# Three orders in a two-network graph kernel: a second-layer group at the head of a stage, the second network's maxima, and its statistics

### Which function is being tuned?

```python
# network 0: three layers, each
scores = leaky_relu(x @ w_i + (x @ w_j)^T + b, 0.2), masked by adj + eye
h  = layernorm(x + softmax(scores) @ x) * g1 + beta1
x  = layernorm(h + gelu(h @ W1 + b1) @ W2 + b2) * g2 + beta2     # W1 256x1024, W2 1024x256
# network 1: one layer
e  = leaky_relu(f1 + f2^T, 0.2), masked by adj        # f1 = (x W^T) a1, f2 = (x W^T) a2
x  = elu(softmax(e) @ x)
```

### Which lines change?

1. TensorE: the first lagging `ffn2` group of stage k-1 goes in front of `ffn1(k, 0)`; it stood behind it and behind the aggregation of stage k+1.
2. VectorE: in phase 2 the second network's maxima go from step 1, behind the mask and the statistics `st1`, to step 0, in front of the split of GELU 0.
3. VectorE, phase 0: the statistics `st3` of `x1` go from step 5 to step 4; the halves of `ea` (steps 3 and 5) go in front of them and of the input statistics `st0`. The phase 1 block is only listed later.
4. ScalarE, phase 0: the two halves of `ob` go from steps 3 and 5 to steps 4 and 6.
5. GpSimd: the `ln` chains of `st3` and of `st0`, in this order, go in front of the products of stage k-1; they stood behind them, `st0` first.

```diff
--- before.py
+++ after.py
@@ -487,6 +487,8 @@
                     pe.wait_ge(b1_ok, L)
                     pe.wait_ge(uu_ok, 1)
                 for step in range(MF):
+                    if step == 0 and has(it, k - 1):
+                        ffn2(it, k - 1, MF - LAG2)
                     if has(it, k):
                         ffn1(it, k, step)
                     if step == 0 and l1 and phase == 2:
@@ -508,7 +510,7 @@
                             pe.wait_ge(l_low, group(it, q - 1, 2, 2))
                             pe.wait_ge(l_high, group(it, q - 1, 2, 2))
                         aggregate(pts, xs[(k + 1) % SLOTS], agg_ps)
-                    if step < LAG2 and has(it, k - 1):
+                    if 0 < step < LAG2 and has(it, k - 1):
                         ffn2(it, k - 1, MF - LAG2 + step)
                     if step == 1 and has(it, k + 2):
                         if l1 and phase == 2:
@@ -647,8 +649,8 @@
                     if step == 5 and has(it, k - 1):
                         act.wait_ge(ln2_small, stage(it, k - 1, 4, 4))
                         norm(rr, rr, ln2, ACT.Identity).then_inc(n2_ok, 1)
-                    if step in (3, 5) and phase == 0 and has_group(it, q - 1):
-                        half = int(step == 5)
+                    if step in (4, 6) and phase == 0 and has_group(it, q - 1):
+                        half = int(step == 6)
                         act.wait_ge(l_low, group(it, q - 1, 2, half + 1))
                         if half == 0 and (not isinstance(it, int) or it * SLOTS + q - 1 >= 2):
                             act.wait_ge(out_st[(q - 1) % 2], it * (16 * SLOTS // 2) + 16 * ((q - 1) // 2))
@@ -786,6 +788,9 @@
                     if step == 0 and has(it, k + 2):
                         score_half(it, k + 2, 0, q - (phase <= 1))
                         score_half(it, k + 2, 1, q - (phase <= 1))
+                    if step == 0 and l1 and phase == 2:
+                        dve.wait_ge(l_kink, group(it, q, 1, 1))
+                        scores_and_max(lrl, lv, lnmax).then_inc(l_max, 1)
                     if step == 1 and has(it, k + 2) and layer(k + 2) == 0:
                         g = (k + 2) // PER * SLOTS + (k + 2) % PER
                         dve.wait_ge(adj_in, group(it, g, 16, 16))
@@ -799,9 +804,6 @@
                         last.then_inc(y_ok, 1)
                         dve.wait_ge(y_ok, stage(it, k + 1, 2, 1))
                         mean_var(st1, mv1).then_inc(y_ok, 1)
-                    if step == 1 and l1 and phase == 2:
-                        dve.wait_ge(l_kink, group(it, q, 1, 1))
-                        scores_and_max(lrl, lv, lnmax).then_inc(l_max, 1)
                     if step == 1 and l1 and phase == 1:
                         second_half(it, k, q, 0)
                     if step == 2 and has(it, k + 2):
@@ -823,21 +825,6 @@
                         low_part(it, k + 1)
                     if step == 4 and crowded:
                         low_part(it, k + 1)
-                    if step == 3 and l1 and phase == 1:
-                        second_half(it, k, q, 1)
-                        dve.wait_ge(adj1_in, group(it, q, 16, 16))
-                        dve.tensor_scalar(mask1[:], adj1[:], 0.0, None, ALU.is_equal).then_inc(mask1_ok, 1)
-                    if step == 5 and l1 and phase == 0:
-                        dve.wait_ge(x_ok, stage(it, q // SLOTS * PER + 2 * SLOTS + q % SLOTS, 2, 2))
-                        stats(x1[q % SLOTS], st3, 0, GB).then_inc(l_stats, 1)
-                        dve.wait_ge(l_stats, group(it, q, 2, 1))
-                        mean_var(st3, mv3).then_inc(l_stats, 1)
-                    if step == 5 and has(it, k + 4) and layer(k + 4) == 0:
-                        g = (k + 4) // PER * SLOTS + (k + 4) % PER
-                        dve.wait_ge(x_in, group(it, g, 16, 16))
-                        stats(xin, st0, 0, GB).then_inc(p_stats, 1)
-                        dve.wait_ge(p_stats, group(it, g, 2, 1))
-                        mean_var(st0, mv0).then_inc(p_stats, 1)
                     if step in (3, 5) and phase == 0 and has_group(it, q - 1):
                         half = int(step == 5)
                         if half == 0:
@@ -851,6 +838,21 @@
                             last = dve.tensor_scalar(ea[:, b, :], (psT, psG[1])[half][:, b % 2 * D:(b % 2 + 1) * D],
                                                      lrinv[:, b:b + 1], 0.0, ALU.mult, ALU.min)
                         last.then_inc(l_low, 1)
+                    if step == 4 and l1 and phase == 0:
+                        dve.wait_ge(x_ok, stage(it, q // SLOTS * PER + 2 * SLOTS + q % SLOTS, 2, 2))
+                        stats(x1[q % SLOTS], st3, 0, GB).then_inc(l_stats, 1)
+                        dve.wait_ge(l_stats, group(it, q, 2, 1))
+                        mean_var(st3, mv3).then_inc(l_stats, 1)
+                    if step == 5 and has(it, k + 4) and layer(k + 4) == 0:
+                        g = (k + 4) // PER * SLOTS + (k + 4) % PER
+                        dve.wait_ge(x_in, group(it, g, 16, 16))
+                        stats(xin, st0, 0, GB).then_inc(p_stats, 1)
+                        dve.wait_ge(p_stats, group(it, g, 2, 1))
+                        mean_var(st0, mv0).then_inc(p_stats, 1)
+                    if step == 3 and l1 and phase == 1:
+                        second_half(it, k, q, 1)
+                        dve.wait_ge(adj1_in, group(it, q, 16, 16))
+                        dve.tensor_scalar(mask1[:], adj1[:], 0.0, None, ALU.is_equal).then_inc(mask1_ok, 1)
                     if step == 7 and has(it, k + 2):
                         dve.wait_ge(probs, stage(it, k + 2, 1, 1))
                         dve.wait_ge(pt_ps, stage(it, k + 2, 1, 1))
@@ -977,6 +979,15 @@
                     pool.wait_ge(rb_ok, stage(it, k + 1, 2, 1))
                     pool.tensor_tensor(rb[h][:], rb[h][:], rows[:, l, 1:2, :].broadcast_to((P, GB, D)),
                                        ALU.add).then_inc(rb_ok, 1)
+                if l1 and phase == 0:
+                    pool.wait_ge(l_stats, group(it, q, 2, 2))
+                    inverse_std(mv3, ln3, l_small, lambda j: group(it, q, 4, j))
+                if has(it, k + 4) and layer(k + 4) == 0:
+                    g = (k + 4) // PER * SLOTS + (k + 4) % PER
+                    pool.wait_ge(p_stats, group(it, g, 2, 2))
+                    if not isinstance(it, int) or it * SLOTS + g >= 1:
+                        pool.wait_ge(relu_ok, group(it, g, 1, 0))
+                    inverse_std(mv0, ln0, p_small, lambda j: group(it, g, 4, j))
                 if has(it, k - 1):
                     l, s = layer(k - 1), (k - 1) % SLOTS
                     pool.wait_ge(n2_ok, stage(it, k - 1, 1, 1))
@@ -987,15 +998,6 @@
                         g = (k - 1) // PER * SLOTS + s
                         pool.wait_ge(x1_ok, group(it, g, 1, 1))
                         pool.tensor_tensor(x1[s][:], x1[s][:], rr[:], ALU.add).then_inc(x_ok, 1)
-                if has(it, k + 4) and layer(k + 4) == 0:
-                    g = (k + 4) // PER * SLOTS + (k + 4) % PER
-                    pool.wait_ge(p_stats, group(it, g, 2, 2))
-                    if not isinstance(it, int) or it * SLOTS + g >= 1:
-                        pool.wait_ge(relu_ok, group(it, g, 1, 0))
-                    inverse_std(mv0, ln0, p_small, lambda j: group(it, g, 4, j))
-                if l1 and phase == 0:
-                    pool.wait_ge(l_stats, group(it, q, 2, 2))
-                    inverse_std(mv3, ln3, l_small, lambda j: group(it, q, 4, j))
 
             walk(pool, window)
```

### Where does the old version spend its time?

One profiled execution on the slowest core, in us unless ns is written; L12 is line 12 of the kernel. 1 busy time (PEld: TensorE's weight loads), 2 busy tenths in 40 slices (PEclk: granted clock), 3 DMA queues, 4 the chain that ended last, 5 costly groups with the idle time before them and its releaser, 6 DMA issues.

```text
span 2622.9 us, 48209 instructions
## 1 busy us (share of the span) xinstructions
PE 2426.1 (92%) x16007; PEld 1698.9 (65%) x16104; DVE 2071.6 (79%) x7192; ACT 2032.3 (77%) x4202; POOL 1682.2 (64%) x1617
## 2 busy tenths in 40 slices
PE   2799999999899999999999998999999999999962
PEld 2576766666666666666666666766666676666641
DVE  3777788878888888888887788888887888878753
ACT  2577778788787888878787888788887888788753
POOL 2356676567765676667765677656776667666762
PEclk7799999999999999999999999999999999999985
DMA  5111221123211222112221222112221122111211
GB/s 174 33 25 25 65 65 29 25 53 77 53 30 29 49 81 49 30 37 67 63 43 28 53 72 59 29 29 49 69 61 29 37 57 73 33 37 37 54 29 40
DMA packets 299273, 129.89 MB, mean 50 GB/s; under 512 B 210960, under 2 KB 297744, under 8 KB 299024
## 3 DMA queue, kind: packets, MB, share of 16 engines
q1 hardware_dynamic: 299024, 126.81, 20.2%
HBM read 59.66 MB, written 16.78 MB: 29 GB/s over the span
## 4 chain that ended last, share of the span: by engine, by line
PE 48%; ACT 20%; DVE 16%; POOL 9%; issue 5%; SPq 1%; DMA 1%; another core or an unknown queue 0%; POOLq 0%; DVEq 0%; ACTq 0%
PE psY L473 19%; PE psH L459 18%; ACT ghi L593 4%; PE psG L438 4%; DVE nhl L697 3%; ACT psH L593 3%; PE psG L459 2%; ACT rr L571 2%; DVE glo L713 2%; ACT e L585 2%; POOL ln L908 2%; DVE st L685 1%; PE psT L425 1%; DVE st L798 1%; ACT L593 1%
## 5 line engine op out<-in xcount | busy, mean ns | idle before, releaser
L473 PE MATMUL psY<-w2h,ghi 128*128 128x256 f16 x3072 | 838.6, 273 | 15.2 <-DVE rr L723 13.7
L473 PE MATMUL psY<-w2l,ghi 128*128 128x256 f16 x3072 | 838.4, 273 | 0.0
L473 PE MATMUL psY<-w2h,glo 128*128 128x256 f16 x3072 | 838.4, 273 | 0.0
L713 DVE TENSOR_TENSOR glo<-psH,ghi 128x512 f16<-128x512 f32 x672 | 459.9, 686 | 284.7 <-ACT psH L593 284.5
L593 ACT ACTIVATE ghi<-psH,b1col 128x512 f16<-128x512 f32 x672 | 464.6, 691 | 271.1 <-PE psH L459 269.6
L459 PE MATMUL psH<-hth,w1h 128*128 128x512 f16 x1344 | 510.7, 380 | 22.7 <-issue 13.4
L459 PE MATMUL psH<-htl,w1h 128*128 128x512 f16 x1344 | 510.4, 380 | 0.0
L459 PE MATMUL psH<-hth,w1l 128*128 128x512 f16 x1344 | 510.4, 380 | 0.0
L593 ACT ACTIVATE psH<-psH,b1col 128x512 f32<-128x512 f32 x672 | 446.1, 664 | 0.0
L473 PEld LDWEIGHTS psY<-w2h,ghi 128*128 128x128 f16 x3072 | 300.9, 98 | 112.5 <-issue 14.2
L473 PEld LDWEIGHTS psY<-w2l,ghi 128*128 128x128 f16 x3072 | 300.9, 98 | 105.3 <-issue 0.6
(11 more groups left out here) (107 smaller groups left out, 4801.1 us busy)
## 6 DMA issues: line engine op xcount, KB each, us to landing
xin<-in_x_dram SPq DMA_DIRECT2D x32, 512.0 KB, 3.7
x<-in_x_dram SPq DMA_DIRECT2D x32, 512.0 KB, 5.0
out_dram<-ob SPq DMA_DIRECT2D x32, 512.0 KB, 2.9
adjin<-in_adj_dram SPq DMA_DIRECT2D x32, 256.0 KB, 3.9
adj<-in_adj_dram SPq DMA_DIRECT2D x32, 256.0 KB, 3.1
glo<-in_L_gnn_W_dram SPq DMA_DIRECT2D x3, 1024.0 KB, 4.7
ghi<-in_L_gnn_W_dram SPq DMA_DIRECT2D x3, 1024.0 KB, 5.1
hth<-nhl SPq DMA_TRANSPOSE x96, 3.1
```

Of the source, the lines that this page charges most:

```text
L473: last = pe.matmul(psY[b // 2][:, b % 2 * D:(b % 2 + 1) * D], g[:, c, b * P:(b + 1) * P], w[:, l, c, :], start=(c == 0 and n == 0 and b % ...
L713: dve.tensor_tensor(glo[:, m, :], hid(it, k, m)[:], ghi[:, m, :], ALU.subtract).then_inc(g_ok, 1)
```

### What were the times without the change?

| | |
|---|---|
| time, median of 3 runs | 2627.84 us (2627.73 to 2629.28) |
| the profiled execution | 2625.04 us, its span 2622.9 us |
| TensorE (PE) busy | 2426.1 us, 92% |
| VectorE (DVE) busy | 2071.6 us, 79% |
| ScalarE (ACT) busy | 2032.3 us, 77% |
| GpSimd (POOL) busy | 1682.2 us, 64% |
| mean granted TensorE clock | 0.971 |
| chain of waits, by engine | PE 48%, ACT 20%, DVE 16%, POOL 9%, issue 5% |

### What was expected?

The prediction took TensorE to bound the kernel, with 68 us idle in mid-kernel; gains of 13, 13 and 6 us made 32 us, less about 7 us returning, leaving 25 us: 2603 us, 8 in 10 between 2590 and 2619 us.

### Did it help?

The kernel now needs 0.75% less time.

| | before | after |
|---|---|---|
| time, median | 2628.29 us (2627.73 to 2629.28, 4 runs) | 2608.17 us (2606.49 to 2610.49, 4 runs) |
| the profiled execution, its span | 2625.04 us, 2622.9 us | 2610.49 us, 2608.4 us |
| VectorE (DVE) busy | 2071.6 us | 2100.3 us |

The ratio is 0.9925, 95% interval 0.991 to 0.9941: about 20 us less.

The account below looks back on a forecast made before the run.

Parts of the forecast that it names:

- three gains that it counted: Shorter TensorE waits for lnmax (13 us), pts (13 us) and rr (6 us), 32 us in sum.
- allowance for returning waits: VectorE and ScalarE work in order with little slack, so about 7 of 32 us return as other waits, leaving 25 us.
- The wait for the turned attention weights (pts): TensorE waits 14.4 us for pts; reordered VectorE statistics and the second-layer group standing first were to recover 13 us.
- The wait for the residual (rr): TensorE waits 13.7 us for rr because hl started late; GpSimd's ln going first was to recover 6 us.
- The way to a slower kernel that the forecast named: GpSimd holds rr's product, TensorE's wait grows about 1 us in two stages of three: about 2650 us; slower, chance 0.05.
- The second network's maxima (lnmax): VectorE forms these maxima about 1.4 to 2 us sooner, against TensorE waits of 1.0 us on average: 13 us gained.

### Why was the prediction right, and where it missed?

The kernel took 2608.17 us against 2628.3 us before; 2603 us had been forecast, with 2590 to 2619 us as the range. The direction was right and the time lay in the range. Of the three gains that it counted two held, and the third, for the second network's maxima, came back as a wait for the mask. Its allowance for returning waits was far too small, and one gain was not seen.

The main cause of the outcome: the kernel is 20 us faster because the new orders take about 52 us of waits from TensorE (15.1 for the second network's maxima, 14.4 for the attention weights, 12.7 for a late transposed tile, 9.5 for the residual), and it is only 20 us faster because 44 us of waits come back, 33 of them for one reason: GpSimd's products of 2.35 us, which its two ln chains (a few small instructions each, from statistics to the inverse deviation) now precede, run while VectorE computes its score products, and hold them. These 256 instructions take 173.8 us instead of 121.4, in the windows that prepare a layer-0 stage, and the mask and the maxima behind them are late. With the ln chain of the input statistics alone put back behind the products, the kernel took 2567.85 us, 40 us less than with the whole change. With the chain left in front and GpSimd's last sum cut to a quarter, it took 2564.69 us, and the waits before the score rows came to 26.0 us. With the whole change these waits, all for the mask, were 59.5 us (44.7 + 14.8), and with the chain put back 26.2 us (16.8 + 9.4), of which 15.3 us are start-up waits that the kernel before has too.

- **The wait for the turned attention weights (pts), 13 us forecast: right.** Of the two sets of statistics that stood in front of VectorE's halves for network 1's output one now goes a step earlier and one behind, and TensorE's wait for pts before the aggregation fell from 14.4 us to nothing. The second-layer group at the head of the stage alone brought it to 2.3 us, so the two means overlap.
- **The wait for the residual (rr), 6 us forecast: right in kind, a little small.** With GpSimd's chain for the second network's statistics (st3) in front, its input hl came without a wait and rr fell from 13.7 to 4.2 us. With both of GpSimd's chains put back it rose to 36.9 us. The way to a slower kernel that the forecast named, a later residual in two stages of three, did not come.
- **Not in the forecast: the late htl.** The 13.4 us that the trace calls "issue" before a stage's first first-layer group were a wait for the transposed low part of its input: each of the 22 ended 0.09 us after that transfer had landed. The group that now stands in front covers them: 0.7 us are left, and 2.5 us with that part of the change alone, which by itself took the kernel to 2612.67 us. The forecast left these waits out.
- **The second network's maxima (lnmax), "I count 13 us": the wait went, the gain did not stay.** The maxima come in time, and with them alone put back behind the statistics the kernel took 2629.79 us, all of the gain lost. But the same score rows now wait for the mask, 59.5 us against 30.4 us before (15.1 for lnmax and 15.3 for the mask). The profile names 14.8 us of this "issue", in 13 waits, and each of them ended 0.10 us after a mask was written. The wait changed its name and grew.
- **"about 7 us to come back as other waits": the step that missed.** 44 us came back before the score rows. The forecast had seen that GpSimd's products would move behind two chains, but priced this only as a late residual. It did not look at what VectorE does at that moment. The trace of the kernel before had the sign of it: the first score product at 1250.67 us took 1.74 us where the next takes 0.41, and the low part at 1324.84 us took 2.78 us where others take 1.19, each begun while a sum of GpSimd ran:

```profile
...
1249.77 2.35 POOL L989 TENSOR_TENSOR x<-x,rr 128x1024 f32<-128x1024 f32 x1
...
1250.67 1.74 DVE L697 CUSTOM_DVE_ANT_0 nhl<-xs,rows 128x256 bf16<-128x256 f32 x1
```

- **Why the total was still near:** an unseen gain of 12.7 us (htl) and a somewhat larger one for rr stood against 37 us more of returned waits than forecast. By the waits that the trace names, 51.7 us went and 44.2 us came, 7.5 us less where 25 us were forecast. The profiled pair differs by 14.5 us: TensorE's whole idle time fell by 5.5 us, and 9.0 us lie in its busy time (2426.1 to 2417.1 us with the same matmuls), as delays too short to show as waits and the covered start of each wait. The forecast had none of these, so that the total came within 5 us is in part luck.

The Trainium skill, "SBUF — State Buffer", section "Who interferes with whom", says that a VectorE instruction with two SBUF inputs contends with a GpSimd instruction that reads SBUF, and calls the ports that the two share an exclusive lock: whoever issues first has them for the whole instruction, and the other fully blocks. The trace agrees: the score product reads xs and a row of weights, both in SBUF, and it ended 0.28 us after GpSimd's instruction, with 2.16 and 2.57 us where 0.41 is its own time. The splits of the GELUs, with one input in PSUM, were not held: of the 672 from psH in the kernel after, 188 began while a GpSimd instruction of over 1.5 us had at least 0.3 us to run, and took 0.68 us in the median, as the 484 others did.

What stays open: the parts of the change do not add up (17.7 us for the TensorE part, 13.8 us for the rest, 20 us together), and the runs show which waits each removes, but not a split of the 20 us among them. The new order of VectorE's and ScalarE's halves was not run by itself. With the chain put back 11 of the 44 us remain before the score rows. And the low parts of the normalised rows were held 24.1 us less in the kernel after; what that gave was not tested.

### What carries over to other kernels?

Before moving an instruction on GpSimd, look at what VectorE does in the time where it will land: a VectorE instruction with both inputs in SBUF that meets a 2.35 us GpSimd product waits for its end, and all behind it is late. Take a wait named "issue" at the head of a group for one that is not explained yet, and compare its end with the landings of transfers (0.09 us apart here) and with the ends of the instructions that the group needs (0.10 us). Where several parts of a change aim at the same stalls, test them one by one: here one half of one of five parts, undone, brought 40 us more, where the whole change had brought 20.

### What did the runs show of the hardware?

- The holding of VectorE is whole, not partial: with a sum of 2.43 us the second score product took 2.57 us, with one of 0.78 us it took 0.93 us, and without one 0.41 us. In the kernel after 49 score products of xs began while a GpSimd instruction of over 1.5 us had at least 0.3 us to run, and each ended 0.28 to 0.29 us after it. It showed in score products of hl and in the low part too.
- TensorE's granted clock fell after some of the longer waits, and not after the short ones. In the kernel after, the stretch of 10 us that holds the end of the wait of 2.88 us at 951.53 us (us, busy time and instructions of TensorE, its weight loads, VectorE, ScalarE and GpSimd, then the granted clock, the DMA share and GB/s):

```profile
...
950.00:960.00 10.00, 8.25 (x46) 5.70 (x48) 8.83 (x30) 6.07 (x16) 5.56 (x7) 0.83 0.25 82
```

A mean of 0.83 means that part of the stretch ran at the lower level (1.2 instead of 2.4 GHz); in the 10 us before and behind it the clock was 1.00. From 200 to 2480 us the sum of (1 - clock) x 10 us over such stretches is 6.8 us in the kernel before, 10.2 us after, and 0.0 us with the chain of st0 put back, whose longest single wait between 200 and 2470 us is 1.03 us. It is 0.0 us too with all parts but TensorE's, where waits reached 2.30 us. After the wait of 2.88 us that ended at 2174.71 us in the kernel after the clock stayed at 1.00 too.
